# Splitting the value projection into high and low parts, and reordering the last routing steps of a four-layer kernel

## The chip, the cores and the metric

The kernel runs on one core of one Trainium2 chip. A core has five engines with queues of their own: TensorE (PE) multiplies matrices into PSUM, VectorE (DVE), ScalarE (ACT) and GpSimd (POOL) work element by element, SyncE (SP) issues transfers. They meet only at semaphores. The metric is the device time of one execution in microseconds (us); less is better.

## The reference, cut to what matters

The input x is 64 sequences (B) of 64 tokens (S) of 256 numbers (D). Four layers follow one another:

```python
x = L0(x)      # per sequence one of three small MLPs, residual, layer norm
x = L1(x)      # adapter with one of 16 experts per sequence, residual, layer norm
# L2: attention and feed-forward
x = ln(src) * (1 + scale) + shift
q, k, v = x @ Wq + bq, x @ Wk + bk, x @ Wv + bv        # 16 heads of 16
probs = softmax(q @ k.T / 4 + attention_bias, masked)
x = x + (probs @ v) @ Wo + bo
x = x + gelu2(ln(x) @ W1 + b1) @ W2 + b2
# L3: mixture of 8 experts, 2 of them per token
h = ln(x); h = (h - mean over tokens) * rsqrt(var) * gamma + beta
gates, idx = top_k(softmax(h @ router_w), 2)
y = sum over the token's two experts e of gate * (relu(h @ exp_w1[e] + b1) @ exp_w2[e] + b2)
return x + y
```

All data is float32.

## The kernel before, in words

**Stages.** First comes L0, sequence by sequence sorted by class, in 18 tiles (functions `r_...`). During its first ten tiles the weights of the later stages are prepared (`setup_...`). Then L1, L2 and the routing of L3 run over 8 groups (NG) of 8 sequences, 512 tokens each. Then the tokens, sorted by expert, go through the experts in 71 tiles of 128 rows (`lay`, `up`, `down`).

**Rounds.** A group passes four streams of steps, A to D in the order A, B, D, C: A is L1, the modulated norm and q, k, v; B is attention; D is the feed-forward; C is the routing. In a round each engine walks the hand-written list ORDER, where stream B works on the group before A's, D on the one before that, and C one further back. So one round holds steps of four groups. Each engine takes its steps strictly in order; a step that an engine has no part in is skipped there. A.v0 and A.v1, the four PSUM units of v, are the last steps of TensorE in a round; ScalarE copies each unit into `vbd`.

**High and low parts.** A float32 product can be given to TensorE as it is, and is then seen in the trace as two matmul records. Or both factors are split into a rounded part of type float32r and the remainder, and three products are added (high by high, high by low, low by high), each of one record. q, k and the first feed-forward product (`in_parts`, `dense`), L0 and the second expert product (`down`) are made so; v is made of plain float32 products of `xmT` and `wv`. The parts of `xmT` are `thigh` and `tlow`; those of the weights lie in `whigh` and `wlow`, made by ScalarE (`high`) and VectorE (a subtraction) in `setup_qk` and `setup_f1`. v's units cover two sequences per product; only the last sequence (b = 7) is joined with sequence 0 in four half products of its own.

**The drain.** After the last round two groups are not finished: group 7 (NG - 1) has stream D and C to go, group 6 (NG - 2) stream C. Their steps follow the list DRAIN on every engine. The names are:

- D.h3, D.f1a to D.f1d, D.f2a, D.f2b, D.r3: feed-forward of group 7 and the statistics of its norm; D.n4: ScalarE copies the residual and normalises (`normalise`, which waits for GpSimd's `rstd`).
- C.h4: TensorE turns the normalised rows, ScalarE scales them; C.tok: VectorE's statistics over tokens, then GpSimd's power `t_rstd`; C.hf: VectorE applies it; C.lg: router product and top two; C.hr: TensorE turns the rows back, ScalarE copies them twice into `hrow`; C.ge: ScalarE's exponential and VectorE's gates (eight small instructions, the last of them increments `gate_step`); C.rk: ranks within an expert and row addresses (`idx_ready`); C.scat: eight indirect transfers from GpSimd that scatter rows to `rows_in`.

**Beside the drain** the second expert weights W2 are split: SyncE loads eight parts of 1 MB, ScalarE rounds them (`high2`, in the order SPLIT), VectorE subtracts (`low2(n)`, one instruction of 128x2048 per expert). They overlay memory of the groups' stage, so that their places in the drain are bound to what has been read. low2(0) and low2(1) stand at D.f1d, 2 to 4 behind D.f2a, 5 behind C.tok of group 7, 6 and 7 behind the plan.

**The plan.** When the ranks of group 7 are known VectorE works out which tile belongs to which expert and raises `plan_ready`. SyncE then loads W1 of the first two tiles, waits until every scattered row has landed, and loads the rows (`load_rows`). TensorE's first expert tile waits for these rows. `b2rows`, the second biases for all partitions, is read first at the end of tile 0 (`take`).

Of the kernel before, what the change touches and what calls it, by code (L numbers as in the profile page):

```python
# [23 lines left out]
F32R = mybir.dt.float32r  # L24
# [8 lines left out]
B, S, D = 64, 64, 256  # L33
P = 128
DC = D // P
GB = 8
GT = GB * S
NG = B // GB
TT = GT // P
H, HD = 16, 16  # L40
FF = 1024
FC = FF // P
A1 = 64
ND = 16
NE, TOPK = 8, 2
# [18 lines left out]

DRAIN = [("D.h3", NG - 1), ("C.h4", NG - 2), ("C.tok", NG - 2), ("D.f1a", NG - 1), ("D.f1b", NG - 1), ("C.hf", NG - 2),
         ("D.f1c", NG - 1), ("D.f1d", NG - 1), ("D.f2a", NG - 1), ("D.f2b", NG - 1), ("D.r3", NG - 1), ("C.lg", NG - 2),
         ("C.hr", NG - 2), ("C.ge", NG - 2), ("D.n4", NG - 1), ("C.rk", NG - 2), ("C.h4", NG - 1), ("C.tok", NG - 1),
         ("C.scat", NG - 2), ("C.hf", NG - 1), ("C.lg", NG - 1), ("C.ge", NG - 1), ("C.hr", NG - 1), ("C.rk", NG - 1),
         ("C.scat", NG - 1)]
SPLIT = [0, 1, 2, 3, 6, 4, 5, 7]  # L70
FILLS = {"A.x1": [("x10", "act", 2), ("x11", "act", 3)], "A.dn": [("dn", "act", 0)], "A.ex": [("ex", "dve", 1)],
# [125 lines left out]
def build(nc, t):  # L197

    ctx = ExitStack()
    with ctx:  # L200
        def sb(name, shape, dt=F32, of=ctx):
            return of.enter_context(nc.sbuf_tensor(name, shape, dt))
# [3 lines left out]
        def sem(name):  # L206
            if name not in sems:
                sems[name] = ctx.enter_context(nc.semaphore(name))
            return sems[name]
# [123 lines left out]
        w2raw0 = cut(0, 2560, [10, D], r_raw)  # L333
        early = gsb("early", [P, NE * FC * D])

        whigh, wlow = (gsb(n, [P, 12 * D], F32R) for n in ("whigh", "wlow"))
        both = lambda a, n: [w[:, a * D:a * D + 2 * n].rearrange("p (k n) -> p k n", k=2) for w in (whigh, wlow)]
        wq, wk, wf1 = both(0, D), both(2, D), both(4, FF)
        downT = gsb("downT", [P, DC, A1])
        upT = gsb("upT", [A1, D])  # L340
        expT = gsb("expT", [A1, ND + 1, A1])
# [46 lines left out]
        w2low, w2high = (sb(n, [P, NE * FC, D], F32R) for n in ("w2low", "w2high"))  # L388
        w2all = w2raw[:, :].rearrange("p (e n) -> p e n", n=D)
        w1slot = [sb(f"w1slot{k}", [P, DC, FF]) for k in range(2)]  # L390
        b2rows = sb("b2rows", [P, NE, D])
        hid = sb("hid", [P, 2, FC, P])
        hid_h, hid_l = (sb(n, [P, 2, FC, P], F32R) for n in ("hid_h", "hid_l"))
        xs = sb("xs", [P, 2, DX])
        xsT = sb("xsT", [P, 2, D])
        ys = sb("ys", [P, 2, D])
# [50 lines left out]
        def drain(steps, then={}):  # L447

            for s, i in DRAIN:
                if s in steps:  # L450
                    steps[s](i)
                    if (s, i) in then:
                        then[s, i]()
# [56 lines left out]
        def _(sp):  # L510
# [110 lines left out]
            store_x(NG - 1)  # L621

            sp.wait_ge(*ua.filled(NG + 1, "r31"))
            sp.dma_start(b2rows[:, :, :], t["L3_cond_exp_b2"].partition_broadcast(P)).then_inc(sem("b2_loaded"), 16)
            pad_rows(sp, range(0, NE // 2))

            def load_tile(t_, k):
# [5 lines left out]
            def load_rows(t_, k):  # L633
                r = sp.value_load(meta[0:1, 1, part(t_, 1)], min_val=0, max_val=(NE * CAP) - P)
                sp.dma_start(xs[:, k, :], rows_in[bass.ds(r, P), :]).then_inc(sem(f"xs_loaded{k}"), 16)
# [6 lines left out]
            sp.wait_ge(sem("x_stored"), 16 * NG)  # L642
            load_rows(0, 0)
            load_rows(1, 1)
            sp.wait_ge(sem("info_kept"), 1)
            load_rows(2, 0)
            with sp.Fori(1, (MT - 1) // 2) as j:
# [15 lines left out]
        def _(pe):  # L663
# [69 lines left out]
            def a_q(i):  # L733
                if ready0(i):
                    pe.wait_ge(sem("l2_loaded"), 16 * len(W_L2))
                    pe.wait_ge(sem("w_split"), 6)
                pe.wait_ge(sem("xm_ready"), i + 1)
                for c in range(2):
                    dense(ua, i, f"q{c}", in_parts(wq, (thigh, tlow), c))
# [5 lines left out]
            def a_v(i, units):  # L745


                for n in units:
                    ua.wait_free(pe, i, f"v{n}")
                    for h, b in enumerate(v_seqs(n)):  # L750
                        o = ua.bank(f"v{n}")[:, h * D:(h + 1) * D]
                        for k in range(2):
                            if b + 1 < GB:
                                last = mm(o, xmT[:, k, b * S:(b + 2) * S], wv[:, k, :], start=(k == 0), stop=(k == 1))  # L754
                        if b + 1 == GB:
                            for j, bj in enumerate((b, 0)):
                                for k in range(2):
                                    last = mm(o[j * S:(j + 1) * S, :], xmT[:, k, bj * S:(bj + 1) * S], wv[:, k, :],
                                              start=(k == 0), stop=(k == 1))
                    ua.fill(last)  # L760
# [72 lines left out]

            def d_f1(i, chunks):
                if ready0(i):
                    pe.wait_ge(sem("w_split"), 7)
                pe.wait_ge(sem("h3_split"), i + 1)
                for f in chunks:
                    dense(ua, i + 2, f"f{f}", in_parts(wf1, (dhigh, dlow), f))
# [293 lines left out]
        def _(act):  # L1133
# [148 lines left out]
            def high(w, whole):  # L1282
                return acts(w[0], whole, ACT.Copy)
# [12 lines left out]
            def setup_qk():  # L1296
                act.wait_ge(sem("l2_loaded"), 16 * len(W_L2))
                high(wq, raw_qk[0]).then_inc(sem("w_high"), 1)
                high(wk, raw_qk[1]).then_inc(sem("w_high"), 1)

            def setup_f1():
                act.wait_ge(sem("wf1_loaded"), 16)
# [130 lines left out]
        def _(v):  # L1433
# [464 lines left out]
                    r_down(t_ - 1, 1 - k)  # L1898

            def setup_qk():  # L1900
                for n, (w, whole) in enumerate(((wq, raw_qk[0]), (wk, raw_qk[1]))):
                    v.wait_ge(sem("w_high"), n + 5)
                    tt(w[1], whole, w[0].bitcast(F32), ALU.subtract).then_inc(sem("w_split"), 1)

            def setup_f1():
                v.wait_ge(sem("w_high"), 7)
                tt(wf1[1], raw(0, FF), wf1[0].bitcast(F32), ALU.subtract).then_inc(sem("w_split"), 1)

            setup = {0: (setup_l1,), 1: (lambda: setup_ex(0),), 2: (lambda: setup_ex(1), setup_angles),
# [41 lines left out]
            def low2(n):  # L1951

                e = SPLIT[n]
                part_e = slice(e * FC, (e + 1) * FC)
                v.wait_ge(sem("w2_high"), n + 1)
                tt(w2low[:, part_e, :], w2all[:, part_e, :], w2high[:, part_e, :].bitcast(F32), ALU.subtract)\
                    .then_inc(sem("w2_parted"), 1)

            steps["D.f1d"] = lambda i: low2(0) or low2(1)
            drain(steps, {("D.f2a", NG - 1): lambda: low2(2) or low2(3) or low2(4), ("C.tok", NG - 1): lambda: low2(5)})  # L1960


            v.wait_ge(*ub.read(NG + 1, "rk"))
# [26 lines left out]
            link(tt(src, src, idle, ALU.subtract))  # L1990
            cp(meta[:, 0, :], e)
            cp(meta[:, 1, :], src).then_inc(sem("plan_ready"), 1)
            for n in range(6, NE):
                low2(n)


# [57 lines left out]
        def _(g):  # L2054
# [55 lines left out]
            def c_scat(i):  # L2110
                wait_apart(g, *ub.read(i + 2, "hr1"))
                g.wait_ge(sem("idx_ready"), i + 1)
                for n in range(TT):
                    for k in range(TOPK):
                        g.indirect_dma_start(out=rows_in, out_offset=bass.IndirectOffsetOnAxis(ap=idx_of(i)[:, n, k:k + 1], axis=0),
                                             in_=hrow_of(i)[:, n, k, :], in_offset=None).then_inc(sem("scattered"), 16)
# [126 lines left out]
```

## Time and profile before

| | us |
|---|---|
| three runs | 1495.31, 1498.71, 1500.89 |
| median | 1498.71 |
| profiled execution | 1501.2 |
| its span, first to last instruction | 1499.2 |
| mean granted TensorE clock | 0.916 of full |

All rows below come from the profiled execution, whose time is 2.0 us above its span and 2.5 us above the median of the runs. Times of a row are counted from the span's start. A granted clock of 1.00 is 2.4 GHz, 0.50 is 1.2 GHz.

### The profile page before, as it was taken

How to read it: one execution, taken by the hardware profiler on the slowest of the kernel's cores; microseconds unless marked ns; L12 is line 12 of the kernel's file. 1: busy time of each engine (PE TensorE's matmuls, PEld its weight loads, DVE VectorE, ACT ScalarE, POOL GpSimd, SP SyncE). 2: the span in 40 equal slices, each digit the busy share in tenths (PEclk: the TensorE clock that was granted, in tenths of full speed). 3: DMA queues.
4: the chain of work that ended last, by engine and by line, in shares of the span. 5: the costliest groups of instructions: out<-in, count | busy, mean ns of one | idle time of the engine just before them, and what ended most of it. 6: DMA issues, size and time to landing. Idle time of an engine off the chain costs nothing.

```text
span 1499.2 us, 33339 instructions
## 1 busy us (share of the span) xinstructions
PE 1244.4 (83%) x9974; PEld 1048.7 (70%) x9975; DVE 848.1 (57%) x2150; ACT 625.9 (42%) x1338; POOL 544.6 (36%) x636
## 2 busy tenths in 40 slices
PE   3598783385989898989899897539999999999993
PEld 3587773153657575756565665339999999999993
DVE  6577774335456858585848574644445444444451
ACT  3355551132747373737364545413333333333331
POOL 4478682213132242434334223332323333233232
PEclk9799996578999999999999998759999999999997
DMA  7311115022223232323204108166666666666664
GB/s 167 92 45 50 42 47 82 27 42 29 43 30 57 29 86 29 85 28 69 43 29 69 43 1 267 59 161 210 183 205 199 187 208 191 194 207 185 203 202 131
DMA packets 152217, 159.57 MB, mean 106 GB/s; under 512 B 81248, under 2 KB 130904, under 8 KB 151960
## 3 DMA queue, kind: packets, MB, share of 16 engines
q1 hardware_dynamic: 132584, 132.56, 32.4%
q0 software_dynamic: 13616, 17.78, 5.8%
q10 hardware_dynamic: 5952, 8.40, 2.0%
q8 instruction: 36, 0.59, 0.2%
q14 instruction: 29, 0.24, 0.1%
HBM read 130.97 MB, written 31.92 MB: 109 GB/s over the span
## 4 chain that ended last, share of the span: by engine, by line
PE 61%; DVE 12%; issue 4%; POOL 3%; ACT 3%; DMA 1%; SPq 1%; POOLq 0%; DVEq 0%; ACTq 0%
PE banks_b L1101 13%; PE banks_a L671 11%; PE banks_a L1088 9%; PE banks_b L1088 8%; PE banks_a L847 4%; PE banks_a L754 3%; PE banks_b L671 2%; PE banks_b L792 2%; PE banks_b L779 1%; PE banks_b L863 1%; DVE more L1590 1%; ACT early L1135 1%; PE banks_a L1076 1%; PE banks_b L771 1%; DVE sc L1519 1%
## 5 line engine op out<-in xcount | busy, mean ns | idle before, releaser
L1101 PE MATMUL banks_b<-w2high,hid_h 128*128 x568 | 166.5, 293 | 0.0
L1101 PE MATMUL banks_b<-w2high,hid_l 128*128 x568 | 160.7, 283 | 0.0
L1101 PE MATMUL banks_b<-w2low,hid_h 128*128 x568 | 160.6, 283 | 0.0
L1135 ACT ACTIVATE hid<-banks_a,b1c 128x128 f32<-128x128 f32 x288 | 82.2, 368 | 181.6 <-PE banks_a L1088 181.6
L1135 ACT ACTIVATE hid<-banks_b,b1c 128x128 f32<-128x128 f32 x280 | 79.9, 369 | 150.1 <-PE banks_b L1088 150.1
L2205 POOL DMA_INDIRECT sums<-ys,idxc x71 | 118.8, 1673 | 55.9 <-POOL idxc L2202 51.2
L1088 PE MATMUL banks_a<-xsT,w1slot 128*128 128x128 f32 x1152 | 136.4, 278 | 0.0
L1088 PEld LDWEIGHTS banks_a<-xsT,w1slot 128*128 128x128 f32 x1152 | 133.8, 195 | 0.0
L1088 PE MATMUL banks_b<-xsT,w1slot 128*128 128x128 f32 x1120 | 130.8, 275 | 0.0
L1088 PEld LDWEIGHTS banks_b<-xsT,w1slot 128*128 128x128 f32 x1120 | 128.2, 192 | 0.0
L847 PE MATMUL banks_a<-late,wff 128*128 128x512 f32 x256 | 123.7, 642 | 1.5 <-ACT early L1135 1.5
L2202 POOL CAST idxc<-sc 128x1 uint32 (+1 forms) x71 | 14.5, 205 | 268.3 <-DMA sums<-ys,idxc 246.1
L2003 DVE COPY xsT<-banks_a 128x256 f32<-128x256 f32 x71 | 30.1, 424 | 143.5 <-PE banks_a L1076 143.5
L1101 PEld LDWEIGHTS banks_b<-w2low,hid_h 128*128 128x128 f32 x568 | 108.6, 191 | 0.0
L1101 PEld LDWEIGHTS banks_b<-w2high,hid_h 128*128 128x128 f32 x568 | 108.5, 191 | 0.0
L1101 PEld LDWEIGHTS banks_b<-w2high,hid_l 128*128 128x128 f32 x568 | 108.5, 191 | 0.0
L2102 POOL TENSOR_TENSOR sc<-sc,smx 128x1024 f32<-128x1024 f32 x32 | 60.2, 1901 | 131.8 <-DVE smx L1525 131.8
L847 PEld LDWEIGHTS banks_a<-late,wff 128*128 128x128 f32 x256 | 52.0, 208 | 63.4 <-issue 60.8
L2017 DVE TENSOR_TENSOR hid_l<-hid,hid_h 128x512 fp32r<-128x512 f32 x142 | 91.4, 684 | 0.0
L2027 DVE TENSOR_TENSOR ys<-banks_b,b2rows 128x256 f32<-128x256 f32 x71 | 30.1, 425 | 82.4 <-PE banks_b L1101 42.5
L1135 ACT ACTIVATE late<-banks_a,colv 128x512 f32<-128x512 f32 x80 | 54.2, 706 | 52.2 <-PE banks_a L671 50.6
L1558 DVE TENSOR_TENSOR dlow<-late,dhigh 128x512 fp32r<-128x512 f32 x16 | 11.1, 692 | 111.7 <-ACT dhigh L1135 111.7
(383 smaller groups left out, 3033.7 us busy)
## 6 DMA issues: line engine op xcount, KB each, us to landing
w1slot<-L_cond_exp_w SPq DMA_DIRECT2D x71, 1024.0 KB, 5.0
early<-fside_Bx16xSxS SPq DMA_DIRECT2D x64, 256.0 KB, 5.4
xs<-rows_in SPq DMA_DIRECT2D x71, 129.0 KB, 4.4
w2raw<-L_cond_exp_w SPq DMA_DIRECT2D x8, 1024.0 KB, 13.2
r_ins<-x SPq DMA_DIRECT2D x72, 64.0 KB, 2.1
early<-x1n SPq DMA_DIRECT2D x8, 512.0 KB, 4.0
sums<-xres SPq DMA_DIRECT2D x8, 512.0 KB, 5.9
x1n<-xmT ACTq DMA_DIRECT2D x36, 64.0 KB, 2.0
```

What stands on the lines that cost most here:

```text
L671: last = mm(o, a, b, start=(k == 0), stop=(k == len(pairs) - 1))
L754: last = mm(o, xmT[:, k, b * S:(b + 2) * S], wv[:, k, :], start=(k == 0), stop=(k == 1))
L792: last = nc.tensor.transpose(ub.bank(f"pt{duo}{k}")[:, m * P:(m + 1) * P], sc[:, n // 8, 2 * (n % 8):2 * (n % 8) + 2, :].rearrange("p a b ...
L847: last = mm(ua.bank(f"g{c}"), wf2[:, k, ck(c)], fT[:, k, :], start=(k == 0), stop=(k == FC - 1))
L1088: last = mm(bank8(2 + 2 * k + h)[:, ck(f % 4)], w1slot[k][:, c, ck(f)], xsT[:, k, ck(c)], start=(c == 0), stop=(c == 1))
L1101: last = mm(bank8(6 + k)[:, 0:D], h[:, k, f, :], w[:, bass.ds(e * FC + f, 1), :].rearrange("p a n -> p (a n)"), start=(f + n == 0), stop=( ...
L1135: return nc.scalar.activation(out, src, func, **kw)
L2003: cp(xsT[:, k, :], bank8(k)[:, 0:D]).then_inc(sem("xsT_copied"), 1)
L2017: tt(hid_l[:, k, at, :], hid[:, k, at, :], hid_h[:, k, at, :].bitcast(F32), ALU.subtract)\
L2027: after(tt(ys[:, k, :], bank8(6 + k)[:, 0:D], b2rows[:, bass.ds(e, 1), :].rearrange("p a n -> p (a n)"), ALU.add), "y_biased", t_ + 1)
L2102: g.tensor_tensor(sc[:, pr, :, :], sc[:, pr, :, :], wide, ALU.subtract)\
L2205: g.indirect_dma_start(out=sums, out_offset=bass.IndirectOffsetOnAxis(ap=idxc[:, k:k + 1], axis=0), in_=ys[:, k, :], in_offset=None, compu ...
```

## The change

v's products of two sequences become six float32r products each (three pairs of parts by two halves of the contraction); the half products of the last sequence stay in float32. For this `whigh` and `wlow` grow by the parts of Wv, made by one more ScalarE copy and one more VectorE subtraction in `setup_qk`, and the counts that are waited for rise by one. In DRAIN, group 7's D.n4 moves ahead of group 6's C.hr, and group 6's C.ge moves behind group 7's C.tok. C.scat waits for `gate_step` as well. low2(5) moves from behind C.tok to behind the plan. `b2rows` is loaded after the first two `load_rows` instead of before the pads, and trades places in memory with `hid` and `hid_h`.

```diff
-         ("C.hr", NG - 2), ("C.ge", NG - 2), ("D.n4", NG - 1), ("C.rk", NG - 2), ("C.h4", NG - 1), ("C.tok", NG - 1),
-         ("C.scat", NG - 2), ("C.hf", NG - 1), ("C.lg", NG - 1), ("C.ge", NG - 1), ("C.hr", NG - 1), ("C.rk", NG - 1),
-         ("C.scat", NG - 1)]
+         ("D.n4", NG - 1), ("C.hr", NG - 2), ("C.rk", NG - 2), ("C.h4", NG - 1), ("C.tok", NG - 1), ("C.ge", NG - 2),
+         ("C.scat", NG - 2), ("C.hf", NG - 1), ("C.lg", NG - 1), ("C.ge", NG - 1), ("C.hr", NG - 1),
+         ("C.rk", NG - 1), ("C.scat", NG - 1)]
...
-        whigh, wlow = (gsb(n, [P, 12 * D], F32R) for n in ("whigh", "wlow"))
+        whigh, wlow = (gsb(n, [P, 14 * D], F32R) for n in ("whigh", "wlow"))
...
-        wq, wk, wf1 = both(0, D), both(2, D), both(4, FF)
+        wq, wk, wf1, wvs = both(0, D), both(2, D), both(4, FF), both(12, D)
...
+        hid = sb("hid", [P, 2, FC, P])
+        hid_h = sb("hid_h", [P, 2, FC, P], F32R)
         b2rows = sb("b2rows", [P, NE, D])
-        hid = sb("hid", [P, 2, FC, P])
-        hid_h, hid_l = (sb(n, [P, 2, FC, P], F32R) for n in ("hid_h", "hid_l"))
+        hid_l = sb("hid_l", [P, 2, FC, P], F32R)
...
             sp.wait_ge(*ua.filled(NG + 1, "r31"))
-            sp.dma_start(b2rows[:, :, :], t["L3_cond_exp_b2"].partition_broadcast(P)).then_inc(sem("b2_loaded"), 16)
...
             load_rows(0, 0)
             load_rows(1, 1)
+            sp.dma_start(b2rows[:, :, :], t["L3_cond_exp_b2"].partition_broadcast(P)).then_inc(sem("b2_loaded"), 16)
...
+                parts = [(x[:, k, :], w[:, k, :]) for x, w in ((thigh, wvs[0]), (thigh, wvs[1]), (tlow, wvs[0])) for k in range(2)]
...
-                        for k in range(2):
-                            if b + 1 < GB:
-                                last = mm(o, xmT[:, k, b * S:(b + 2) * S], wv[:, k, :], start=(k == 0), stop=(k == 1))
-                        if b + 1 == GB:
+                        if b + 1 < GB:
+                            for k, (x, w) in enumerate(parts):
+                                last = mm(o, x[:, b * S:(b + 2) * S], w, start=(k == 0), stop=(k == len(parts) - 1))
+                        else:
...
                 high(wk, raw_qk[1]).then_inc(sem("w_high"), 1)
+                high(wvs, wv).then_inc(sem("w_high"), 1)
...
-                for n, (w, whole) in enumerate(((wq, raw_qk[0]), (wk, raw_qk[1]))):
+                for n, (w, whole) in enumerate(((wq, raw_qk[0]), (wk, raw_qk[1]), (wvs, wv))):
...
-            drain(steps, {("D.f2a", NG - 1): lambda: low2(2) or low2(3) or low2(4), ("C.tok", NG - 1): lambda: low2(5)})
+            drain(steps, {("D.f2a", NG - 1): lambda: low2(2) or low2(3) or low2(4)})
...
-            for n in range(6, NE):
+            for n in range(5, NE):
                 low2(n)
...
                 g.wait_ge(sem("idx_ready"), i + 1)
+                wait_apart(g, sem("gate_step"), 4 * i + 4)
```

## Rows read from the trace of the kernel before

**Rows 1.** The page: share of the chain that ended last, by line.

```profile
PE banks_b L1101 13%; PE banks_a L671 11%; PE banks_a L1088 9%; PE banks_b L1088 8%; PE banks_a L847 4%; PE banks_a L754 3%; PE banks_b L671 2%; PE banks_b L792 2%; PE banks_b L779 1%; PE banks_b L863 1%; DVE more L1590 1%; ACT early L1135 1%; PE banks_a L1076 1%; PE banks_b L771 1%; DVE sc L1519 1%
```

**Rows 2.** Busy time by stretch, expert stage; clock and DMA share at the end.

```profile
1000.00:1484.00 484.00, 475.47 (x4118) 474.87 (x4117) 230.56 (x568) 162.09 (x568) 148.72 (x211) 0.99 0.63 188
```

**Rows 3.** The chain in order of time, q and k of two groups.

```profile
300.64 8.02 PE banks_a L671 x24
...
601.32 5.75 PE banks_a L671 x24
```

**Rows 4.** Timeline of TensorE, v of one group: start, us, count.

```profile
606.91 6.21 PE L754 MATMUL banks_a<-wat,xmT 128*128 128x256 f32 x28
613.04 1.09 PE L758 MATMUL banks_a<-wat,xmT 128*64 128x256 f32 x8
```

**Rows 5.** Timeline of TensorE in L0: first of twelve, and the next line's first.

```profile
203.33 0.28 PE L1019 MATMUL banks_b<-w2hi,thigh 128*128 x1
...
204.77 0.40 PE L979 MATMUL banks_a<-thigh,r_w 128*128 128x256 f32 x2
```

**Rows 6.** Timeline of ScalarE, the copies of v's last unit.

```profile
614.19 0.82 ACT L1135 ACTIVATE early<-banks_a 64x256 f32<-64x256 f32 x3 [1.14 <-PE banks_a L758]
```

**Rows 7.** Timeline of ScalarE, L0, behind the two copies of `setup_qk`.

```profile
115.30 0.84 ACT L1135 ACTIVATE r_ins<-banks_a,b1t 128x256 f32<-128x256 f32 x2 [0.79 <-issue]
```

**Rows 8.** Timeline of VectorE, L0, the two subtractions of `setup_qk`.

```profile
125.09 1.28 DVE L1903 TENSOR_TENSOR wlow<-xres,whigh 128x512 fp32r<-128x512 f32 x2
```

**Rows 9.** Timeline of ScalarE in the drain.

```profile
950.74 2.07 ACT L1135 ACTIVATE hrow<-banks_b 128x512 f32<-128x512 f32 x4 [0.92 <-PE banks_b L687]
...
954.23 1.06 ACT L1135 ACTIVATE xres<-banks_a 128x512 f32<-128x512 f32 x2
...
958.33 1.63 ACT L1135 ACTIVATE more<-banks_b,colv 128x512 f32<-128x512 f32 x2 [1.21 <-PE banks_b L696]
959.86 1.90 ACT L1135 ACTIVATE w2high<-w2raw 128x2048 fp32r<-128x2048 f32 x1
```

**Rows 10.** Timeline of TensorE in the drain, C.h4 of group 7.

```profile
957.17 1.97 PE L696 MATMUL banks_b<-ident,more 128*128 128x128 f32 x8 [4.29 <-ACT more L1135]
```

**Rows 11.** Timeline of VectorE in the drain.

```profile
954.36 0.17 DVE L1617 TENSOR_SCALAR gp<-ge 128x4 f32<-128x4 f32 x1 [2.04 <-ACT ge L1135]
...
955.26 0.16 DVE L1625 TENSOR_SCALAR tok<-tok 128x4 f32<-128x4 f32 x1
...
959.14 2.12 DVE L1573 BATCH_NORM_STATS2 st<-more 128x6 f32<-128x64 f32 x16 [2.57 <-ACT more L1135]
...
962.10 2.28 DVE L1956 TENSOR_TENSOR w2low<-w2raw,w2high 128x2048 fp32r<-128x2048 f32 x1
...
984.44 4.48 DVE L1956 TENSOR_TENSOR w2low<-w2raw,w2high 128x2048 fp32r<-128x2048 f32 x2
```

**Rows 12.** Timeline of GpSimd in the drain.

```profile
951.35 0.20 POOL L2075 TENSOR_TENSOR nm_D<-nm_D,rs_D 128x4 f32<-128x4 f32 x1
962.26 4.88 POOL L2108 TENSOR_TENSOR t_rstd<-t_var,mhalf 128x16 f32<-128x16 f32 x1 [10.71 <-DVE t_var L1581]
...
985.45 2.11 POOL L2115 DMA_INDIRECT rows_in<-late,idx_last  x1 [0.30 <-issue]
...
990.06 0.96 POOL L2115 DMA_INDIRECT rows_in<-late,idx_last  x1 [0.30 <-issue]
```

**Rows 13.** All eight powers of C.tok: min, median, max in ns; first and last start.

```profile
L2108 POOL TENSOR_TENSOR t_rstd<-t_var,mhalf x8: 2900/2936/4879, 472.7 to 962.3; 128x16 f32<-128x16 f32 x8
```

**Rows 14.** Timeline of GpSimd in a round, the norm's scale.

```profile
646.52 2.37 POOL L2094 TENSOR_TENSOR early<-early,g1row 128x1024 f32<-128x1024 f32 x1
```

**Rows 15.** Timeline of VectorE in the same round, a step of C.hf.

```profile
646.81 2.11 DVE L1588 TENSOR_TENSOR t_add<-sty,t_mm 128x16 f32<-128x16 f32 x1 [0.22 <-DVE t_mm L1587]
```

**Rows 16.** The chain in order of time, the last scatter's landing.

```profile
990.06 6.85 DMA rows_in<-late,idx_last
```

**Rows 17.** Transfers by line: size, median us to landing.

```profile
b2rows<-L_cond_exp_b SPq DMA_DIRECT2D x1, 1024.0 KB, 5.5
```

More of the change, by code:

```diff
@@ L735, in a_q @@
                     pe.wait_ge(sem("l2_loaded"), 16 * len(W_L2))
-                    pe.wait_ge(sem("w_split"), 6)
+                    pe.wait_ge(sem("w_split"), 7)
                 pe.wait_ge(sem("xm_ready"), i + 1)
@@ L835, in d_f1 @@
                 if ready0(i):
-                    pe.wait_ge(sem("w_split"), 7)
+                    pe.wait_ge(sem("w_split"), 8)
                 pe.wait_ge(sem("h3_split"), i + 1)
@@ L1905, in setup_f1 @@
             def setup_f1():
-                v.wait_ge(sem("w_high"), 7)
+                v.wait_ge(sem("w_high"), 8)
                 tt(wf1[1], raw(0, FF), wf1[0].bitcast(F32), ALU.subtract).then_inc(sem("w_split"), 1)
```

## The prediction

> **What bounds the kernel now.** I read three views. First the page's chain of work that ended last, by line: nearly all of it is TensorE, the expert products first, and the plain float32 products of v (L754) hold 3% of it, about 45 us [rows 1]. Then the table by stretch: from 1000 to 1484 us TensorE is busy 475.47 of 484 us at a granted clock of 0.99, which is the 2.4 GHz level, so the expert stage runs at TensorE's own pace and whatever makes its first tile start earlier moves the end by as much [rows 2]. Last the timelines engine by engine, for the two places that the change touches: v at the end of a round, and the drain, where no engine is full and a line of waits sets the pace. The first tile's rows come 6.85 us behind the last scatter [rows 16].
>
> **v, what it costs now.** One group's v is 28 records of plain float32 from 606.91 to 613.04: 6.13 us, 0.219 us each, and then the eight records of the last sequence, which stay [rows 4]. ScalarE sits idle 1.14 us before it copies v's last unit, and what ends that wait is TensorE [rows 6]. So here the copies follow the products, not the other way, and the next group's steps follow the copies.
>
> **v, what it costs then.** The 28 records are two for each product, so there are 14 products, two halves of the contraction for each of 7 sums. Each sum now takes three pairs of parts by two halves, one record each: 7 x 6 = 42. The price of one is in L0, where the same shape runs (128 columns of parts held, 256 columns of weights moved, a new held operand each time): twelve from 203.33 to 204.77 are 0.120 us each [rows 5]. 42 x 0.120 = 5.04 us, so 1.09 us less per group, 8.7 us over eight groups. A bound below it: if each of the four units lost 0.1 us at its start, 5.5 us remain of the gain; above: if the half products' start also closes up, 9.5 us. I take 8.7, for q and k in front of v are of the same type, and nothing new is waited for: their parts are the ones that v reads.
>
> Here a rule of the Trainium skill speaks against the change. The row first: with a new held operand for every product the spacing is 0.120 us, so its loading is hidden behind the running product [rows 5]. "TensorE: Matmul & The Clock Gate", Part 3, section "The mechanism" (under "What overlaps and what doesn't"), says that a weight load overlaps with running matmuls only when the row groups differ, and its section on LDWEIGHTS gives 128 columns / 1.2 = 107 ns for one; for full-height operands the pair would then be about 0.21 us, an estimate from that page, v would be 9.0 us a group, and the sum would come out some 20 us slower instead of faster. The trace does not agree with it.
>
> **v, preparation.** VectorE's two subtractions for q and k take 1.28 us [rows 8], so a third adds 0.64 at most to a chain through L0; I take 0.6, because VectorE is the engine on which the next tile's parts wait, and 0 is the lower bound. ScalarE's third copy, of the same 128x512, stands in front of 0.79 us of idle time [rows 7] and costs nothing; without that cover it would cost as much as VectorE's.
>
> **The drain, step by step.** GpSimd has group 7's norm ready at 951.35 + 0.20 = 951.55 [rows 12]. ScalarE is then at group 6's four `hrow` copies (950.74 to 952.81) and its exponential, and begins D.n4 at 954.23 [rows 9]; TensorE's C.h4 starts at 957.17 [rows 10], ScalarE's scaling at 958.33 [rows 9], C.tok at 959.14 [rows 11].
>
> 1. With D.n4 first it starts at 951.6, 2.6 us sooner, and C.h4 at 954.6. But C.hr's copies (2.07 us) now stand behind D.n4 and before the scaling, and they hold the PSUM bank of C.h4's second half. D.n4 ends at 954.5, the copies at 956.6, and scaling starts there rather than at 958.33: 1.7 us is what C.tok gains. C.h4's two halves took 1.97 us [rows 10], so its first half is done at 955.6 and its second, released in the middle of the copies, at about 956.7, in time for both.
> 2. low2(5) leaves the place behind C.tok. GpSimd's power starts there within 0.2 us of it [rows 11, 12] and takes 4.88 us, where its median is 2.94 [rows 13]: 1.9 us come back. 0 if the power was late for another reason, which I doubt, since the median lies close to the minimum.
> 3. C.ge of group 6 is now behind C.tok. ScalarE comes to its exponential after the scaling (958.2) and the last high part (1.90 us [rows 9]), and from the copies' end at 952.81 to the first gate instruction at 954.36 it was 1.55 us before [rows 9, 11]; so the gates can begin at 961.6. They take 954.36 to 955.42, about 1.05 us [rows 11]. The power would run from 960.5 to 963.5, so the gates fit beneath it and cost 0, if VectorE can run then. But a VectorE instruction under a GpSimd one has waited before: `t_add`, on 16 columns, took 2.11 us and ended at 648.92, as GpSimd's multiplication did at 648.89 [rows 14, 15], where a gate instruction takes 0.17. If the gates wait for the power in the same way, up to 1.05 us is lost. I take 0.8.
> 4. Together 1.7 + 1.9 - 0.8 = 2.8 us to the ranks of group 7 and to the plan. C.scat of group 6 on GpSimd (which now waits for the gates too) begins as much earlier, so it is not in the way of group 7's.
> 5. low2(5) now stands behind the plan, as the first of three instead of two. The sixth scatter, begun during such an instruction, took 2.11 us instead of 0.96 [rows 12]. The third puts one more scatter off: 1.15 us, with 0 and 2.28 (its whole length) as bounds; I take 1.0. VectorE itself has time: `low2` ended at 984.44 + 4.48 = 988.92 [rows 11], and the rows land at 996.9 [rows 16].
> 6. So the last scatter is issued 1.8 us sooner. Its landing took 6.85 us [rows 16], behind the 2 MB of W1 that the plan releases; those move 2.8 us sooner. Between the two I take 2.3 us for the drain; from both sides it is 0 (nothing comes back in 2, all is lost in 3 and 5) to 3.7.
>
> The Trainium skill's page "SBUF — State Buffer", section "SBUF: two separate sides", says that VectorE (with two SBUF inputs or in a two-port mode) and GpSimd share a port pair that one of them holds for a whole instruction while the other fully blocks. Step 2's 4.88 against 2.94 us and `t_add` agree. By that rule taken strictly all of 1.05 would be lost in step 3, and the drain would give 2.0 instead of 2.3.
>
> **At no cost.** `b2rows` (1 MB, 5.5 us to landing [rows 17]) now goes between the rows of tile 1 and tile 2 on SyncE's queue. Behind it wait the rows of tile 2 and W1 of tile 2; TensorE first has two `up` to do, and VectorE reads the biases only after tile 0's `down`. If that cover were gone the first tile would wait up to 5.5 us. C.scat's added wait is met in the rounds, since C.ge stands twelve steps ahead of it in ORDER.
>
> **The sum.** From the profiled execution: 1501.2 - 8.7 + 0.6 - 2.3 = 1490.8 us. That execution lies 2.5 us above the median of the runs, so for the median I say 1498.7 - 10.4 = 1488.3 us, 0.7% less. Its own range is 1484.5 to 1491.2. A difference under 0.5%, 7.5 us, can hardly be told from none; the three runs alone lie 5.6 us apart.
>
> **Rivals.**
> - *The clock takes it back.* The same 24 products of q and k took 8.02 us in one group and 5.75 in another [rows 3], because the granted clock had fallen in the wait ahead. With other lengths of rounds this falls elsewhere; two more such groups give 4.5 us back: 1493, no change. It can go the other way too (1484). Chance 0.12.
> - *v is not the pace.* If ScalarE's copies or another stream held the round, only the drain would show: 1498.7 + 0.6 - 2.3 = 1497, no change. ScalarE's idle 1.14 us speaks against it [rows 6]; for it, only that 1.09 us nearly uses that up if the copies of k are late. Chance 0.08.
> - *The drain gives nothing.* Steps 3 and 5 take all that 1 and 2 give, the last scatter lands when it did: 1498.7 - 8.1 = 1490.6, on the border of what can be told. Chance 0.12.
> - *Slower: v's records don't overlap.* If each of the 42 records at this place cost what a record there costs now, 0.219 [rows 4], v would take 9.2 us, 3.1 more per group: 1498.7 + 24.5 - 1.7 = 1521. It decides from a spacing of 0.146 us on for v alone (6.13 / 42). The twelve of L0 speak against it [rows 5]. The Trainium skill's rule on weight loads, above, would give nearly the same. Chance 0.03.
>
> **How the numbers follow.** The forecast has 0.65 and is faster throughout. Of the third rival half is faster (0.06); with it 0.71, and 0.01 of the clock's better side: 0.72. No change: 0.11 + 0.08 + 0.06 = 0.25. Slower: 0.03. The range reaches from 1483 (9.5 for v, 3.7 for the drain, and the clock's better side in part) up to 1496, which takes in the clock and most of "v is not the pace", and leaves out the slower case.
>
> **What will show it.** In the profile after: v's L754 place with 42 records from start to end in 5.0 to 5.1 us, and a period of rounds about 1.1 us shorter; D.n4's first copy at once behind `nm_D`; `t_rstd` of group 7 at 2.9 us; the gates of group 6 ending with or just behind it; three low parts behind the plan and two or three scatters above 1.5 us; the first rows some 2 us nearer to D.r3. The prediction is wrong if v's records come more than 0.13 us apart, if TensorE waits for something new behind v, or if tile 0 waits for `b2rows`.

## The result and the profile after

Median of four runs after the change: 1482.49 us (1479.88 to 1484.89), against 1498.83 before; the ratio is 0.9893, 95% interval [0.9868, 0.9918]. So the kernel is 16.3 us faster, where 10.4 were forecast, and 1482.49 lies just under the range (1483 to 1496). The profiled execution after the change took 1479.88 us (span 1478.0, clock 0.922): it is the lowest of its four runs, and that of before was the highest of its own, so some 5 us of the difference between the two profiles are spread between executions. What follows is read from steps, not from the two ends.

The page's chain by line, answering to [rows 1]: v's line is now L756, still 3%.

```profile
PE banks_b L1103 14%; PE banks_a L672 11%; PE banks_a L1090 9%; PE banks_b L1090 8%; PE banks_a L849 4%; PE banks_a L756 3%; PE banks_b L672 2%; PE banks_b L794 2%; PE banks_b L781 1%; DVE more L1593 1%; PE banks_b L865 1%; ACT early L1137 1%; PE banks_a L1078 1%; DVE sc L1522 1%; PE banks_b L773 1%
```

The chain in order of time, after the change: q and k of the groups of [rows 3], then v and its half products [rows 4], and at the end the last scatter's landing [rows 16].

```profile
299.83 8.36 PE banks_a L672 x24
...
593.98 5.74 PE banks_a L672 x24
599.72 5.03 PE banks_a L756 x42
604.75 1.05 PE banks_a L760 x8
...
969.30 6.50 DMA rows_in<-late,idx_last
```

v is 42 records in 5.03 us, 0.120 each, as forecast; on the chain the 28 plain ones took 6.04. The reader sees that q and k of the fifth group start 7.3 us sooner than in [rows 3] (593.98 against 601.32), after four groups and with the first only 0.8 us sooner: 1.6 us a round, where v's records give 1.0.

The drain. ScalarE (answering to [rows 6, 9]), VectorE ([rows 8, 11]), GpSimd ([rows 12]) and SyncE, timelines after the change:

```profile
605.83 0.83 ACT L1137 ACTIVATE early<-banks_a 64x256 f32<-64x256 f32 x3 [0.99 <-PE banks_a L760]
...
934.73 1.08 ACT L1137 ACTIVATE xres<-banks_a 128x512 f32<-128x512 f32 x2 [1.83 <-POOL nm_D L2078]
935.70 1.94 ACT L1137 ACTIVATE more<-banks_a,nm_D,rs_D 128x256 f32<-128x256 f32 x4
937.50 2.09 ACT L1137 ACTIVATE hrow<-banks_b 128x512 f32<-128x512 f32 x4
939.41 1.52 ACT L1137 ACTIVATE more<-banks_b,colv 128x512 f32<-128x512 f32 x2
```

```profile
123.42 0.68 DVE L1906 TENSOR_TENSOR wlow<-wat,whigh 128x512 fp32r<-128x512 f32 x1
...
940.29 2.12 DVE L1576 BATCH_NORM_STATS2 st<-more 128x6 f32<-128x64 f32 x16 [3.20 <-ACT more L1137]
...
944.27 0.17 DVE L1620 TENSOR_SCALAR gp<-ge 128x4 f32<-128x4 f32 x1 [0.95 <-ACT ge L1137]
...
944.69 0.16 DVE L1622 TENSOR_TENSOR gd<-gp,ge 128x4 f32<-128x4 f32 x1
...
945.18 0.16 DVE L1628 TENSOR_SCALAR tok<-tok 128x4 f32<-128x4 f32 x1
...
963.68 6.68 DVE L1959 TENSOR_TENSOR w2low<-w2raw,w2high 128x2048 fp32r<-128x2048 f32 x3
```

```profile
934.41 0.20 POOL L2078 TENSOR_TENSOR nm_D<-nm_D,rs_D 128x4 f32<-128x4 f32 x1
...
943.41 2.90 POOL L2111 TENSOR_TENSOR t_rstd<-t_var,mhalf 128x16 f32<-128x16 f32 x1 [8.79 <-DVE t_var L1584]
...
964.69 2.11 POOL L2119 DMA_INDIRECT rows_in<-late,idx_last  x1 [0.31 <-issue]
967.10 1.90 POOL L2119 DMA_INDIRECT rows_in<-late,idx_last  x1 [0.30 <-issue]
969.30 1.90 POOL L2119 DMA_INDIRECT rows_in<-late,idx_last  x1 [0.31 <-issue]
```

```profile
964.61 1.69 SPq L630 DMA_DIRECT2D w1slot<-L_cond_exp_w  x2
976.58 1.44 SPq L635 DMA_DIRECT2D xs<-rows_in  x2
978.07 0.43 SPq L645 DMA_DIRECT2D b2rows<-L_cond_exp_b  x1
```

Counted from GpSimd's `nm_D` (951.35 before [rows 12], 934.41 after): C.tok starts at 5.88 us, 7.79 before; the power ends at 11.90, 15.79 before; the gates of group 6 lie wholly under the power (944.27 to 945.34) at 0.16 to 0.18 us each; the low parts behind the plan start at 29.27, 33.09 before; the last scatter's instruction ends at 36.79, 39.67 before; and the scattered rows have landed at 41.39, 45.56 before. So in its own stretch the drain gives 4.2 us where 2.3 were forecast.

### The profile page after: what moved, and what is told of

Read it like the earlier page. It is cut to its first block, busy times and chain, and to the rows that moved or that the text cites. A ratio compares the mean times of both kernels' runs of the same rounds, so it can differ in the third digit from the quotient of the medians.

```text
span 1478.0 us, 33574 instructions
## 1 busy us (share of the span) xinstructions
PE 1231.9 (83%) x10086; PEld 1042.9 (71%) x10087; DVE 848.8 (57%) x2151; ACT 627.3 (42%) x1339; POOL 542.9 (37%) x636
## 4 chain that ended last, share of the span: by engine, by line
PE 61%; DVE 12%; issue 4%; POOL 3%; ACT 3%; DMA 1%; SPq 1%; POOLq 0%; DVEq 0%; ACTq 0%
PE banks_b L1103 14%; PE banks_a L672 11%; PE banks_a L1090 9%; PE banks_b L1090 8%; PE banks_a L849 4%; PE banks_a L756 3%; PE banks_b L672 2%; PE banks_b L794 2%; PE banks_b L781 1%; DVE more L1593 1%; PE banks_b L865 1%; ACT early L1137 1%; PE banks_a L1078 1%; DVE sc L1522 1%; PE banks_b L773 1%
## 5 line engine op out<-in xcount | busy, mean ns | idle before, releaser
L2030 DVE TENSOR_TENSOR ys<-banks_b,b2rows 128x256 f32<-128x256 f32 x71 | 30.1, 425 | 82.2 <-PE banks_b L1103 42.3
L2016 DVE CAST hid_h<-hid 128x512 fp32r<-128x512 f32 x142 | 60.4, 426 | 18.9 <-ACT hid L1137 15.2
## 6 DMA issues: line engine op xcount, KB each, us to landing
w2raw<-L_cond_exp_w SPq DMA_DIRECT2D x8, 1024.0 KB, 13.4
```

Of the source, the lines that this page charges most:

```text
L2016: cp(hid_h[:, k, at, :], hid[:, k, at, :]).then_inc(sem("hid_high"), 1)
L2030: after(tt(ys[:, k, :], bank8(6 + k)[:, 0:D], b2rows[:, bass.ds(e, 1), :].rearrange("p a n -> p (a n)"), ALU.add), "y_biased", t_ + 1)
```

## The experiments

Three times tell where a difference lies: when VectorE starts `nm_D` of group 7 (all that comes ahead of the drain), from there to TensorE's first instruction of tile 0 (it turns the loaded rows), and from that to the end of the span. A line is one profiled execution; medians and ratios are over all its runs.

| kernel | v, us a group | median us | ratio to before, 95% | `nm_D` at | to tile 0 | to the end |
|---|---|---|---|---|---|---|
| before | 6.04 | 1498.83 | 1 | 949.94 | 49.90 | 499.36 |
| before again (e4) | 6.04 | one run, 1500.85 | | 950.09 | 49.46 | 499.35 |
| drain, old v (e7) | 6.04 | 1496.21 | 0.9981 [0.9971, 0.9992] | 949.32 | 45.80 | 499.18 |
| drain alone (e3) | 6.04 | 1497.74 | 0.9996 [0.9985, 1.0007] | 950.78 | 45.61 | 499.61 |
| v padded (e5) | 6.00 | 1498.93 | 1.0007 [0.9996, 1.0018] | 944.21 | 45.90 | 499.29 |
| plain v, shorter (e9) | 5.18 | 1486.62 | 0.9899 [0.9883, 0.9915] | 942.82 | 45.94 | 499.64 |
| v in parts alone (e2) | 5.03 | 1487.56 | 0.9925 [0.9901, 0.9950] | 936.05 | 49.19 | 499.36 |
| changed | 5.03 | 1482.49 | 0.9893 [0.9868, 0.9918] | 933.01 | 45.75 | 499.24 |
| changed again (e1) | 5.03 | 1483.32 | 0.9904 [0.9886, 0.9923] | 931.71 | 45.24 | 499.55 |
| v of two pairs (e6) | 3.35 | 1469.25 | 0.9801 [0.9788, 0.9813] | 922.43 | 45.63 | 499.34 |

The last column is constant within 0.5 us: nothing of the change reaches the expert stage. The column before it has two values, 49.2 to 49.9 and 45.2 to 45.9, by the drain alone. All other differences between these profiles lie ahead of `nm_D`.

**e1, the changed kernel again; e4, the kernel before again.** No edit.

> The changed kernel once more, against the kernel before. The first comparison gave 16.3 us, where v's records (8 x about 1.05 us) and the drain (4.15 us in the two profiles) explain about 12.5. Theory A (the remaining 3.5 to 4 us are spread between executions, mostly the level of the granted clock at q, k and the products behind waits): over five rounds the gain comes out at 12 to 14 us. Theory B (the rounds gain more than v's own records, for each time and systematically): 16 us or more again, and the second profile shows the rounds about 17 us shorter again.

> The kernel before, one more profile. Theory A (clock spread): its rounds differ from the first profile's by some us, with q and k at another level in other groups, so that D.r3 of group 7 lies nearer to 945 than to 948.1 us. Theory B: the same rounds within 1 us, 948 us again.

Measured: 14.4 us faster (11.5 to 17.1) over six runs, between the two theories; the second profiles speak for B. The kernel before again has `nm_D` at 950.09, not near 945, and the changed one at 931.71. So in these profiles the rounds give more than v's records. The table by stretch shows how far apart they can lie, in the longest and the shortest rounds of the two kernels. The kernel before again: from q and k of group 2 to q and k of group 7, then q and k of group 4 and, in the same round, the router's product (L863) and D.f2a behind it; the column third from the end is the granted clock.

```profile
438.74:840.52 401.78, 368.53 (x2851) 252.03 (x2851) 271.12 (x716) 211.83 (x340) 139.79 (x142) 0.93 0.26 50
598.85:606.21 7.36, 7.36 (x25) 5.90 (x26) 2.80 (x17) 3.40 (x7) 3.46 (x5) 0.77 0.05 19
652.85:655.45 2.60, 2.60 (x17) 2.60 (x18) 2.37 (x10) 0.00 (x0) 0.50 (x1) 0.71 0.00 0
655.45:665.13 9.68, 9.68 (x18) 4.14 (x19) 6.54 (x28) 0.63 (x1) 0.51 (x1) 0.72 0.00 0
```

The same stretches of the changed kernel again (there the router's product is L865):

```profile
438.80:824.98 386.18, 352.10 (x2920) 241.63 (x2921) 270.61 (x714) 212.03 (x340) 140.34 (x142) 0.96 0.27 52
592.66:598.42 5.76, 5.76 (x26) 4.77 (x27) 2.81 (x17) 3.38 (x7) 2.28 (x3) 1.00 0.00 1
644.02:646.29 2.27, 2.27 (x17) 2.27 (x18) 2.04 (x10) 0.00 (x0) 0.17 (x1) 0.82 0.00 0
646.29:654.62 8.33, 8.33 (x18) 3.62 (x19) 6.87 (x28) 0.63 (x1) 0.85 (x1) 0.84 0.00 0
```

Five rounds took 401.8 and 386.2 us, 15.6 apart, of which v's records are 5 x 1.01 = 5.0. The rest goes with the clock: TensorE was granted 0.93 and 0.96 of it, so (1 - 0.93) x 401.8 = 28 us of full speed were missing and (1 - 0.96) x 386.2 = 15 (each good to 2 us, by the rounding of the clock). In this round the same three pieces take 7.36 + 2.60 + 9.68 = 19.6 us and 5.76 + 2.27 + 8.33 = 16.4. q and k of the changed kernel run wholly at 2.4 GHz there, where before their first part ran at 1.2.

This pair of profiles must not be read as the rule. In the first two profiles the same stretch, before and after, differs less:

```profile
442.18:840.32 398.14, 364.47 (x2851) 249.08 (x2851) 271.09 (x715) 211.86 (x340) 139.81 (x142) 0.95 0.27 51
438.52:826.26 387.74, 353.68 (x2920) 242.79 (x2920) 270.56 (x714) 212.03 (x340) 140.40 (x142) 0.96 0.27 52
```

There q and k gain nothing: over all eight groups they took 53.5 us before and 53.1 after, and in group 5 it is the changed kernel that runs them partly at 1.2 GHz (granted 0.77). The router's product behind them is what got faster. The chain, first before, then after:

```profile
680.36 5.74 PE banks_a L671 x24
...
732.74 3.58 PE banks_b L863 x16
```

```profile
670.32 7.33 PE banks_a L672 x24
...
723.24 1.95 PE banks_b L865 x16
```

Over the five rounds the router's product took 15.1 to 15.8 us in the four profiles with v as before and 11.8 to 14.5 in the seven with v as changed; D.f2a took 81.6 to 82.2 and 80.9 to 83.9. The five rounds took 398.1 to 401.8 and 386.2 to 392.5 us. Without v's own records that is 367.9 to 371.6 and 361.0 to 367.4: the upper end, e12 below, gained hardly more than its records.

**e2, v alone; e3, the drain alone; e7, the drain in the kernel before.** e2 takes DRAIN and low2(5) back to what they were, e3 takes the products of v back, e7 puts three edits alone into the kernel before:

```diff
+         ("D.n4", NG - 1), ("C.hr", NG - 2), ("C.rk", NG - 2), ("C.h4", NG - 1), ("C.tok", NG - 1), ("C.ge", NG - 2),
...
-            drain(steps, {("D.f2a", NG - 1): lambda: low2(2) or low2(3) or low2(4), ("C.tok", NG - 1): lambda: low2(5)})
+            drain(steps, {("D.f2a", NG - 1): lambda: low2(2) or low2(3) or low2(4)})
...
+            for n in range(5, NE):
...
+                wait_apart(g, sem("gate_step"), 4 * i + 4)
```

> v in three products, with DRAIN and the place of low2(5) as before (the memory layout and the place of the b2rows load as in the changed kernel). Theory A (v gives what its records give): 8 to 8.7 us faster, ratio 0.9943. Theory B (more than its records): 12 us or more, ratio 0.992 or less. Theory C (v is not the pace): under 2 us.

> The drain's order, the place of low2(5) and the late b2rows, with v in plain float32 products as before (the third split of weights is still made). Prediction on record: 2.3 us less 0.6 of preparation. Theory A (from the two profiles): 4.1 us faster, ratio 0.9973, and the first expert tile's rows turn up 47.6 us behind the statistics D.r3 of group 7, not 51.8. Theory C (the drain gives nothing): 0 to 1 us.

> The kernel before with the drain's part alone: the order of DRAIN, low2(5) behind the plan, the added wait of C.scat; v, the splits, the memory and the b2rows load as before. The drain alone with the third split gave 0.6 us although its profile shows the rows 3.8 us nearer to D.r3. Theory A (the third split and what it shifts ahead of the rounds eat it): now 3.5 to 4.5 us faster, 1494 us. Theory B (the spread of the rounds hides it, or something behind the drain takes it back): 0 to 2 us.

Measured: e2 is 11.2 us faster (7.5 to 14.8), e3 0.6 (-1.0 to 2.2), e7 2.8 (1.2 to 4.3). v is the pace (theory C of e2 falls), and alone it gives 3 us more than its records, though the interval reaches down to them. The drain shortens its own stretch by 4 us in every profile that has the whole of it. e7's interval agrees with that; e3's, with 3.5 expected (4.1 less 0.6 for the third split), does not. By the time e3 comes out as its theory C and e7 between its two, and e1, which adds the drain to e2, is 3.1 us ahead of it by the ratios. Its profile has the longer kind of rounds (401.8 us for five, e7 398.2), but the kernel before shows both kinds in its two profiles (398.1, 401.8), so that one profile doesn't tell whether the third split brings them about. That stays open.

**e5, v padded; e9, plain v shortened; e6, v of two pairs.** Is it the form of v's products that keeps the clock up, or the length of the round? e5 has the new form and the old length, e9 the old form and nearly the new length (two half sums of the contraction are left out), e6 a length far below (the pair high by low is left out).

```diff
+                            if h == 0:
+                                for x, w in parts[:2]:
+                                    mm(o, x[:, b * S:(b + 2) * S], w, start=True, stop=True)
                             for k, (x, w) in enumerate(parts):
```

```diff
-                            if b + 1 < GB:
+                            if b + 1 < GB and not (k == 1 and h == 0 and n < 2):
...
```

```diff
-                parts = [(x[:, k, :], w[:, k, :]) for x, w in ((thigh, wvs[0]), (thigh, wvs[1]), (tlow, wvs[0])) for k in range(2)]
+                parts = [(x[:, k, :], w[:, k, :]) for x, w in ((thigh, wvs[0]), (tlow, wvs[0])) for k in range(2)]
```

> The changed kernel with v brought back to its old length: in each of the four units the first sum's first two products are issued once more ahead of it, and overwritten (50 records of 0.120 us, 6.0 us, where plain float32 took 6.04). Theory A (only the length of v counts: what the rounds gain above v's own records comes from where the fall of the granted clock lands in a shorter round): the clock's pattern of before comes back, q and k take 7.4 and 6.2 us in turns, and the time is 1497 to 1499 us, that of the drain alone. Theory B (the form counts: behind split records the granted clock stays up better than behind plain ones): only the 8 x 0.96 = 7.7 us of the added records are lost: 1491 us.

> The kernel of the drain alone (v in plain float32), with two of v's fourteen products left out (the second half of the contraction in one sum of each of the first two units): 24 records of 0.216 us, 5.2 us, nearly the length of v in parts (5.03) in the old form. Theory A (v's length decides where the clock's fall lands, not its form): the rounds change as they did with parts, and the time is 1484 to 1487 us, 11 to 14 us under the drain alone, where the records themselves give 8 x 0.86 = 6.9. Theory B (the form counts): 6.9 us less than the drain alone, 1491 us.

> The changed kernel without the pair high by low in v (28 records of 0.120 us instead of 42; that pair of the computation is left out). Theory A (v's length by its records, the clock's pattern another again): 8 x 14 x 0.120 = 13.4 us less by the records, 1470 us, and up to 6 us to either side by the clock. Theory C (with shorter v another stream, ScalarE's copies or the chain on VectorE, sets the round): less than 6 us gained, 1478 us or more.

Measured: e5's eight added records a group cost 15.6 us (1483.32 to 1498.93), twice their own 7.7, and the kernel is as long as before. e9 takes 0.86 us a group from plain v, 6.9 us in all, and is 11 us (by medians) to 14.5 (by ratios, 0.9996 to 0.9899) faster than e3. So the form isn't it; theory A holds from both sides: from 6.0 to 5.2 (e9) or 5.0 us a group (e5 against e1), the time falls about twice as fast as the records do. e5's profile, with 397.3 us for five rounds, is that of its shortest execution (1491.3 us of 1491.3 to 1502.7), so the pattern of its median one was not seen, only its time.

That the surplus is the clock can be read from all runs, since each has its span and mean granted clock. (1 - clock) x span is the time missing to full speed. Against the kernel before in the same comparison it is on average 5.0 us less in e1 and 0.5 more in e3, 0.9 more in e5 and 5.5 less in e9. So from e5 to e1 and from e3 to e9 alike some 6 us come from the clock (each mean is good to about 1 us), and the rest, 9.3 and 7.6, is not far from the records' 7.7 and 6.9.

e6 takes 13.4 us of records more and gains 14.1 on e1, as its theory A forecast. But its records did not all reach the end: by the runs' clocks 6.0 of the 14.1 are the clock's. On its chain v stands in the first group only; in the other seven ScalarE's copies end the round, as theory C had it, though with a larger gain. q, k and the copies behind them in group 2 of e6:

```profile
435.94 5.50 PE banks_a L672 x12
...
442.16 1.82 ACT more L1137 x4
443.98 2.92 ACT early L1137 x5
...
450.67 0.63 PE banks_a L697 x4
```

**e12, the order alone; e10, the low parts put off; e8 and e11, W1 put off.** What sets the landing of the scattered rows? e12 puts low2(5) back under the power; e10 holds all three low parts until the last scatter is issued; e8 loads W1 of both tiles behind the wait for the scattered rows; e11 is e10 with W1 of tile 1 behind the rows.

```diff
+            v.wait_ge(sem("b1_ready"), 1)
             for n in range(5, NE):
                 low2(n)
```

```diff
             load_tile(0, 0)
-            load_tile(1, 1)
...
             load_rows(1, 1)
+            load_tile(1, 1)
```

> The changed kernel with low2(5) put back behind C.tok of group 7 (only the order of DRAIN changed). Step 2 of the prediction says that the power t_rstd then takes 4.88 us again and that 1.9 us are lost to the plan, step 5 that the scatters behind the plan get 0.94 us back. If the rows follow the plan they come 1.9 us later after D.r3 (47.4 us); if they follow the last scatter, 1.0 us later (46.5 us). The gates of group 6, which then share the time under the power with low2(5), should end later too.

> The changed kernel with the three low parts behind the plan put off until the last scatter is issued (VectorE waits for GpSimd's first copy of biases). The last scatter then is issued 2.85 us sooner (three scatters at 0.96 us instead of 2.11, 1.90 and 1.90). Theory A (the landing follows the last scatter): the first tile's rows come 2.8 us sooner after D.r3, about 42.7 us instead of 45.5. Theory B (the landing follows the W1 loads): 45.5 us as before, less than 0.5 us gained.

> The changed kernel with SyncE's order behind the plan altered: both W1 loads stand behind the wait for the scattered rows (W1 of tile 0, rows of tile 0, W1 of tile 1, rows of tile 1). Theory A (the landing of the last scatters is set by the 2 MB of W1 ahead of them): the wait ends about 4 us sooner, at the last scatter's issue plus some 2 to 3 us, while the first tile then waits for its W1 (about 5 us), net 0 to 2 us slower. Theory B (the landing follows the last scatter's issue by about 6 us whatever else runs): the wait ends when it did, and the kernel is 5 us slower.

> The same, and W1 of tile 1 is loaded behind the rows of tiles 0 and 1, so that 1 MB instead of 2 goes ahead of the last scatters' landing. Theory A (both the scatters' issue and the traffic ahead of them set the landing): rows 3.5 to 5 us nearer to D.r3 than in the changed kernel, 1479 us. Theory B (only one of them): 1 to 3 us. Against both: W1 of tile 1 comes late for its products, which then wait, 0 to 3 us lost.

From VectorE's `nm_D` of group 7, in us (changed: e1):

| | W1 issued | last scatter ends | rows' load issued | tile 0 |
|---|---|---|---|---|
| changed | 31.57, 2 MB | 38.18 | 43.00 | 45.24 |
| e12 | 33.56, 2 MB | 39.22 | 45.13 | 47.32 |
| e10 | 31.60, 2 MB | 35.15 | 43.97 | 46.14 |
| e11 | 31.61, 1 MB | 35.16 | 41.40 | 43.64 |
| e8 | 40.62, behind the wait | 38.17 | 41.80 | 46.62 |

In e12 the timelines of VectorE and GpSimd show low2(5) under the power again, and the gates behind it at their own length:

```profile
953.42 2.28 DVE L1959 TENSOR_TENSOR w2low<-w2raw,w2high 128x2048 fp32r<-128x2048 f32 x1
955.62 0.18 DVE L1620 TENSOR_SCALAR gp<-ge 128x4 f32<-128x4 f32 x1
...
956.05 0.16 DVE L1622 TENSOR_TENSOR gd<-gp,ge 128x4 f32<-128x4 f32 x1
```

```profile
953.59 4.88 POOL L2111 TENSOR_TENSOR t_rstd<-t_var,mhalf 128x16 f32<-128x16 f32 x1 [8.79 <-DVE t_var L1584]
```

The power is 1.98 us longer, W1 2.0 later and tile 0 1.6 to 2.1 (against 45.24 to 45.75 of the two changed profiles), though the last scatter is only 1.0 later: the rows follow the plan. e12's one execution took 1491.48 us, 9 more than the changed kernel's median, of which the drain explains 2: its `nm_D` comes at 943.19, with only 6.8 us gained ahead of it, and its edit touches nothing there. So with v's new length too a single execution can miss the better clock.

In e10 (one execution, 1482.14 us) the last scatters take 0.96 us each and the last one ends 3.0 us sooner, and the rows come no sooner. GpSimd and SyncE:

```profile
967.46 0.96 POOL L2120 DMA_INDIRECT rows_in<-late,idx_last  x1 [0.30 <-issue]
968.72 0.96 POOL L2120 DMA_INDIRECT rows_in<-late,idx_last  x1 [0.30 <-issue]
```

```profile
966.13 1.66 SPq L630 DMA_DIRECT2D w1slot<-L_cond_exp_w  x2
978.50 1.44 SPq L635 DMA_DIRECT2D xs<-rows_in  x2
```

With 1 MB less ahead, in e11, they come 1.6 to 2.1 us sooner, and the end of the span is 498.91 us behind tile 0, so W1 of tile 1 isn't missed. SyncE:

```profile
965.86 0.41 SPq L630 DMA_DIRECT2D w1slot<-L_cond_exp_w  x1
975.65 1.45 SPq L635 DMA_DIRECT2D xs<-rows_in  x2
```

In e8, with no W1 ahead, the wait has ended by 40.62, when W1 is issued, 2.4 us behind the last scatter, where the changed kernel's rows go 4.8 us behind it; tile 0 then waits for its W1 and starts its first expert product at 50.73 instead of 46.55 us. The median is 1483.38, no longer than e1's, so this delay is shown in the trace alone. Over all the kernels with 2 MB ahead the rows' load is issued 11.3 to 12.4 us behind W1's issue. So theory B of e10 and, for the landing, theory A of e8 hold (the wait ended 2.4 to 3.0 us sooner, not 4): what lands last are the scattered rows behind the W1 traffic. For e11 it is theory B, only one of the two counts. e11 takes 1481.05 us, 0.9873 [0.9858, 0.9889]: it beats the kernel before. Over the changed kernel its trace shows 1.6 to 2.1 us at this place; the intervals of the two overlap.

## Why the prediction was wrong

**v.** The term was 42 x 0.120 = 5.04 us against 6.13. It measured 5.03 against 6.04 on the chain: 8.1 us over eight groups, 8.7 forecast. The rivals "v is not the pace" and "v's records don't overlap" fall by the same rows.

**The clock: the step that failed.** The prediction held the clock for a draw, as a rival of either sign, worth 4.5 us at a chance of 0.12, with 0.01 for its better side, and left it out of the sum. By the medians it is no draw. Of the 16.3 us, 8.1 are v's records and 4.2 the drain; some 4 are left for the clock by this difference. e5 puts 7.9 us on it (15.6 - 7.7), e9 4 to 7.6, e2 3; the runs' own clocks give 5.0 for e1 (the drain's idle time included) and some 6 in e5 and e9. So its size is 3 to 8 us, most likely about 5. Its sign and its cause, v's length and not its form, are shown by e5 and e9. The place was wrong as well: the rival looked to q and k, and in the first two profiles these are even; what got faster in every profile is the router's product, by 0.6 to 4.0 us over five rounds. It is a matter of averages: e12's execution shows hardly anything of it. What stays open is why just this length of round is the good one. Shorter rounds gain from the clock too (e6), but there ScalarE's copies take over from v.

The Trainium skill, "TensorE: Matmul & The Clock Gate", section "What's actually happening", notes that where the clock changes differs from run to run of the same kernel, and advises against fitting to it. The spread within a kernel agrees (1478.4 to 1487.0 for e1). Between kernels the medians differ by more than the records (e5, e9), so here the clock's share was also a property of the kernel.

**Preparation.** The third subtraction took 0.68 us (the two before it 1.28 [rows 8]). What it costs can't be read behind it: the first q and k of the kernel before alone start at 300.64 us in one profile [rows 3] and at 296.54 in the other. 0.6 is neither confirmed nor refuted.

**The drain: a term that was mis-sized.** Step 1 gave 1.9 us to C.tok (1.7 forecast), step 2 gave 1.98 to the power (1.9). Step 3 was mis-sized: the gates cost 0, not 0.8, since none of them waited under the power. With it the plan came 3.8 us sooner rather than 2.8. Step 5 was right in its rows (one more scatter at 1.90 instead of 0.96, 0.94 us) and wrong in what it sets: step 6 let the landing lie between the last scatter and the plan, and e10 and e11 show that it goes with the plan and the W1 loads alone. So all of the 3.8 us arrived, 4.2 measured in the stretch, against 2.3. In the whole time no comparison shows the full 4.2 (0.6, 2.8 and 3.1 us), so that sum rests on the stretch.

The Trainium skill's "SBUF — State Buffer", "SBUF: two separate sides", would have made the two-input gate instruction (L1622) wait for the whole power. It took 0.16 us under it, after the change and in e12; only the 128x2048 subtraction held the power up (4.88 against 2.90 us). `t_add`'s 2.11 us [rows 14, 15], beside GpSimd's multiplication of 128x1024, agree with the Trainium skill's rule, and misled the step. The Trainium skill's box on transfers issued by GpSimd, in the same section, says that VectorE in a two-port mode keeps their descriptors from being written. It does not name subtractions of two inputs, but the scatters behave so beside them (2.11, 1.90, 1.90 us beside the low parts, 0.96 without them in e10).

**The range.** With its own bounds (9.5 and 5.5 us for v, 0 and 0.64 for the preparation, 3.7 and 0 for the drain) the forecast's own range would be 1485.5 to 1493.8, not 1484.5 to 1491.2.

**At no cost.** b2rows in its new place delayed nothing: from tile 0 to the end it is 499.2 to 499.6 us in every kernel of the first table, with the old place (before, e4, e7) or the new.

## What to carry to other kernels

When a repeated round gets shorter or longer, compare the granted clock of the pieces behind each wait before and after, and give the clock a term in the sum, not only a chance. Do it over several executions, for one pair of profiles can show the opposite. A length changed both ways (padded, and shortened in the old form) shows whether it is the length. Ask of every transfer that is waited for what was put on the DMA engines ahead of it: here 1 MB of weights that nothing needed yet held the rows back by 2 us, and three microseconds gained at the last scatter's issue were worth nothing.

## What the runs showed of the hardware

- From 6.0 to 5.2 or 5.0 us of v a group the kernel's time fell by 11 to 16 us for 7 to 8 of work (e3 to e9, e5 to e1). The time missing to the full clock fell by some 6 us in both.
- The same 24 products of q and k took 5.7 us at a granted clock of 1.00 and 7.3 at 0.77, within one execution of either kernel.
- A product of 128x128 by 256 columns took two records of 0.216 us in plain float32 and one of 0.120 in float32r parts (6.04 us for 28 records, 5.03 for 42).
- Small VectorE instructions of one and of two inputs ran at 0.16 to 0.18 us under a GpSimd power of 2.90 us; a VectorE subtraction of 128x2048 made the same power take 4.88.
- A scatter's issue takes 0.96 us on GpSimd, and 1.9 to 2.1 beside VectorE's wide subtraction; its landing behind 2 MB of W1 came 11.3 to 12.4 us after W1's issue, whether the last scatter ended 6.6 or 3.6 us behind it.
